# Corrections of shared segments by scans over 12x80 and one 80x80 matrix of chains, with rows, x and weights loaded at other times

## The chip, the cores and the metric

The kernel runs on one NeuronCore of a Trainium2 chip. The metric is the device time of one execution in microseconds (us). TensorE is called PE, VectorE DVE, ScalarE ACT, GpSimd POOL and SyncE SP.

## The reference, cut to what matters

```python
h = layernorm(x)                                  # 10000 x 768, 12 heads of 64
ft = einsum('nhd,ed->nhe', h, W_fc)
e = leaky_relu(a1[src] + a2[dst])                 # 10000 edges, sorted by dst
m = segment_max(e, dst); ee = exp(e - m[dst])
alpha = ee / segment_sum(ee, dst)[dst]
agg = segment_sum(alpha[:, :, None] * ft[src], dst)
x = x + relu(einsum('nhd,ed->nhe', h, W_res) + agg)
u = rms_norm(layernorm(x)); logits = slots . l2_normalize(u)
y = softmax over tokens (logits) ^T u             # 64 slots
y = fc2[slot](gelu(fc1[slot](y) + b1)) + b2
x = x + softmax over slots (logits) y
```

## The kernel before, in words

Each engine has its own program, written out by hand, and they meet by semaphores. Rows are taken in tiles of 128: 79 tiles of nodes (the last has 16 rows) and 80 tiles of edges. There are four stages.

1. Statistics: every tile of x is loaded, normalised and multiplied; rows `node_rows` and a small `node_table` go to DRAM.
2. Edges, in 20 groups of four tiles. POOL gathers the source rows (line 582) into a ring of 16 tiles, DVE and PE make the softmax weights of each segment within the tile and the weighted sums (lines 1384 and 794), ACT copies each tile's rows to `zo` (`rows_out`), and SP stores them to `seg_rows` (line 450). A row of `seg_rows` is 768 sums, 12 sums of weights and 12 maxima, 792 floats. A segment that runs over the border of a tile is there in parts, one to each tile.
3. Corrections of these parts, then the node loop. SP loads into `rr` the last row of each of the 80 tiles (line 453); POOL gathers into `ff` the row in which each tile's first segment ends (line 593). DVE spreads the maxima into `bd` (80x960), PE broadcasts them (line 834), DVE adds the mask `chain`, reduces and subtracts (1433 to 1441), ACT takes the exponential (1121), PE transposes it head by head (840), DVE forms weights `bwT`, and PE multiplies them with `rr` head by head (844, 846: 24 products). DVE scales and adds (1452 to 1460), POOL scatters `ff` back (597), and `b_fix` counts its landing. Everything of the node loop waits for `b_fix`.
   The node loop (`walk` over laps of NU = 6 tiles) does for tile t: POOL gathers its rows of `seg_rows` into `agg` (line 615, `gather`), ACT normalises x into `hn` (`hh`), PE transposes it (`x_transposes`), ACT evicts it (`ev1`), PE multiplies by W_res (`x_products`, 899), DVE adds (`gat`, line 1516), makes x1, its statistics and `uu`, PE transposes that and makes slot logits. Groups of three tiles share a running softmax (`group_exp` on ACT, `group_scale` and `group_weights` on DVE). ACT's order for step t is `ev1(t+1)`, `hh(t+2)`, at every third tile from the fifth on `group_exp`, `ev3(t-1)`, `square(t-1)`. SP's `nodes_io` for step t is: from t = 6 on a wait for x1 of tile t-6, the load of x of tile t into `xn`, and from t = 3 on a store of x1 of tile t-3 (after a wait for it).
4. The slots' network on 32 weight loads of 1152 KB (`load_w`), and the mix back into x. RS = 8 of these loads and 16 small loads of biases (line 473) are issued by SP once `ff` has landed, before its wait for `b_fix`.

## Time and profile before

| | us |
|---|---|
| median of 3 runs | 1131.65 (1130.22 to 1133.78) |
| the profiled execution | 1133.47 |
| span of its trace | 1131.7 |
| PE busy | 927.7 (82%) |
| DVE busy | 839.8 (74%) |
| ACT busy | 572.1 (51%) |
| POOL busy | 448.8 (40%) |
| mean DMA rate | 274 GB/s |

The profiled execution lies 1.8 us above the median of the runs. Busy shares are means over stages that differ; the rows below are read by stage. Times in the rows count from the start of the span. In the rows a matmul of float32 is recorded as several instructions.

### The profile page before, as it was taken

The page shows a single profiled execution, that of the slowest core. Times are in us where ns is not written, and L with a number is a line of the kernel's source. Part 1 is how long each engine was busy: PE and PEld are TensorE (multiplying, and loading weights), DVE is VectorE, ACT ScalarE, POOL GpSimd, SP SyncE. Part 2 cuts the span into 40 slices and gives each one's busy share as a digit, 9 for nine tenths or more (in the row PEclk, how much of TensorE's full clock was granted, in tenths as well). Part 3 has the DMA queues.
Part 4 walks back from the last instruction along what each step waited for, and adds up shares of the span by engine and source line. Part 5 has one row for each costly group of instructions (what it writes and reads, how often), then busy time and mean ns, then how long its engine had stood idle before and what let it go on. Part 6 is the DMA issues. An engine that isn't in the chain of part 4 may idle for free.

```text
span 1131.7 us, 25001 instructions
## 1 busy us (share of the span) xinstructions
PE 927.7 (82%) x7795; PEld 739.6 (65%) x7795; DVE 839.8 (74%) x1693; ACT 572.1 (51%) x1125; POOL 448.8 (40%) x593
## 2 busy tenths in 40 slices
PE   1878888968799996389999999999999766577777
PEld 0877788855456563278888888888888554344444
DVE  4777788826588875279999999999999676375455
ACT  1666777734255553057667666676666321122111
POOL 1055622158688830155455444554445331000000
PEclk9999999969799998599999999999999888989888
DMA  3799999877999985976666565655554479999999
GB/s 134 229 310 312 309 324 330 296 246 230 331 365 363 371 312 216 342 239 207 221 197 197 190 199 186 196 189 183 184 185 159 170 283 398 396 360 414 414 414 379
DMA packets 121697, 310.60 MB, mean 274 GB/s; under 512 B 25836, under 2 KB 27272, under 8 KB 121642
## 3 DMA queue, kind: packets, MB, share of 16 engines
q1 hardware_dynamic: 87946, 236.09, 57.6%
q0 software_dynamic: 15488, 51.24, 14.8%
q10 hardware_dynamic: 18208, 22.57, 5.5%
q8 instruction: 31, 0.51, 0.2%
q14 instruction: 24, 0.20, 0.0%
HBM read 197.56 MB, written 127.09 MB: 287 GB/s over the span
## 4 chain that ended last, share of the span: by engine, by line
DVE 35%; PE 23%; issue 17%; DMA 14%; ACT 3%; POOL 3%; ACTq 2%; DVEq 2%; SPq 1%; POOLq 0%
DVE gat L1516 7%; DVE x L1519 7%; DMA xa<-x 6%; PE ps L991 4%; DMA out<-xo 4%; PE ps L794 3%; DVE bnn L1521 3%; DVE uu L1533 2%; DVE bnn L1522 2%; PE ps L974 2%; PE ps L734 2%; POOL xg L582 2%; PE ps L959 2%; PE ps L724 2%; DVE vv L1384 2%
## 5 line engine op out<-in xcount | busy, mean ns | idle before, releaser
L582 POOL DMA_INDIRECT xg<-node_rows,src_i x80 | 127.6, 1595 | 39.6 <-issue 26.6
L562 POOL DMA_INDIRECT tga<-node_table,dst_i x80 | 85.2, 1065 | 141.2 <-DMA node_table<-table 101.1
L899 PE MATMUL ps<-wres,hnT 128*128 128x128 f32 x948 | 120.6, 278 | 2.0 <-ACT hnT L1011 1.8
L724 PE MATMUL ps<-wfc,haT 128*128 128x132 f32 x948 | 120.6, 277 | 0.4 <-ACT table L1011 0.4
L1626 DVE TENSOR_TENSOR xo<-ps,xo 128x768 f32<-128x768 f32 x79 | 75.4, 957 | 58.2 <-PE ps L991 50.8
L615 POOL DMA_INDIRECT agg<-seg_rows,ixn x80 | 87.5, 1094 | 70.7 <-POOL ixn L612 64.8
L899 PEld LDWEIGHTS ps<-wres,hnT 128*128 128x128 f32 x948 | 113.3, 194 | 3.4 <-ACT hnT L1011 2.4
L862 PE MATMUL ps<-slT,uT 128*128 128x64 f32 x948 | 114.8, 271 | 0.9 <-ACT uT L1011 0.9
L724 PEld LDWEIGHTS ps<-wfc,haT 128*128 128x128 f32 x948 | 113.5, 191 | 0.6 <-issue 0.6
L862 PEld LDWEIGHTS ps<-slT,uT 128*128 128x128 f32 x948 | 112.1, 192 | 1.2 <-ACT uT L1011 1.1
L794 PE MATMUL ps<-vv,same 128*128 128x512 f32 x160 | 92.2, 659 | 13.3 <-DVE vv L1384 13.3
L1011 ACT ACTIVATE uT<-ps 128x768 f32<-128x768 f32 x79 | 63.6, 805 | 70.9 <-PE ps L905 70.9
L734 PE MATMUL ps<-ident,ha 128*128 128x128 f32 x474 | 70.1, 285 | 33.8 <-DVE ha L1297 33.2
L1011 ACT ACTIVATE exT<-ps 128x256 bf16<-128x256 f32 x79 | 29.1, 382 | 131.0 <-PE ps L1002 95.4
L1011 ACT ACTIVATE hnT<-ps 128x768 f32<-128x768 f32 x79 | 64.0, 810 | 60.7 <-PE ps L853 60.7
L1132 ACT ACTIVATE hn<-xn,table 128x768 f32<-128x768 f32 x80 | 81.4, 1019 | 24.3 <-DMA xn<-x 24.3
L1011 ACT ACTIVATE zo<-ps 128x768 f32<-128x768 f32 x80 | 64.8, 810 | 56.7 <-PE ps L795 55.2
L1516 DVE SCALAR_TENSOR_TENSOR gat<-agg,has_edge,ps 128x768 f32<-128x768 f32 x79 | 79.7, 1008 | 12.8 <-PE ps L899 9.2
L1533 DVE SCALAR_TENSOR_TENSOR uu<-x,mvn,wn 128x768 f32<-128x768 f32 x79 | 80.2, 1016 | 5.6
L991 PE MATMUL ps<-y_a,exT 128*128 128x512 bf16 (+1 forms) x158 | 56.5, 358 | 32.5 <-ACT exT L1011 24.8
L734 PEld LDWEIGHTS ps<-ident,ha 128*128 128x128 f32 x474 | 51.6, 143 | 46.1 <-DVE ha L1297 34.4
L853 PE MATMUL ps<-ident,hn 128*128 128x128 f32 x474 | 67.0, 278 | 15.5 <-ACT hn L1132 15.5
(246 smaller groups left out, 2025.6 us busy)
## 6 DMA issues: line engine op xcount, KB each, us to landing
wr<-w SPq DMA_DIRECT2D x32, 1152.0 KB, 13.9
seg_rows<-zo SPq DMA_DIRECT2D x80, 396.0 KB, 5.7
node_rows<-frow SPq DMA_DIRECT2D x78, 396.0 KB, 3.7
xn<-x SPq DMA_DIRECT2D x79, 384.0 KB, 3.4
xa<-x SPq DMA_DIRECT2D x78, 384.0 KB, 4.5
x_dram<-x SPq DMA_DIRECT2D x78, 384.0 KB, 2.6
out<-xo SPq DMA_DIRECT2D x78, 384.0 KB, 11.7
xo<-x_dram ACTq DMA_DIRECT2D x54, 384.0 KB, 13.2
```

Source lines behind the costliest of these rows:

```text
L562: g.indirect_dma_start(out=tga[:, k, :], out_offset=None, in_=node_table[:, :], in_offset=bass.IndirectOffsetOnAxis(ap=dst_i[:, k:k + 1], ...
L582: g.indirect_dma_start(out=xg[:, t % XR, :], out_offset=None, in_=node_rows[:, :], in_offset=bass.IndirectOffsetOnAxis(ap=src_i[:, t:t + 1 ...
L615: g.indirect_dma_start(out=agg[:, r, :], out_offset=None, in_=seg_rows[:, :], in_offset=bass.IndirectOffsetOnAxis(ap=ixn[:, r, :], axis=0) ...
L724: last = mm(bank(4 + 2 * b + c // 3, FC, c % 3 * FC), haT[:, b, c * P:(c + 1) * P], wfc[:, c, :], start=True, stop=True)
L734: last = tr(bank(2 * b, P, c * P), ha[:, b, c * P:(c + 1) * P], ident[:, :])
L794: mm(bank(2 * b), same[:, n % 2, j, :], vv[:, j, 0:512], start=True, stop=True)
L862: last = mm(bank(LOGITS[par], S, k * S), uT[:, c * P:(c + 1) * P], slT[:, c, :], start=(c == 0), stop=(c == C - 1))
L899: last = mm(bank(3, P, c * P), hnT[:, c * P:(c + 1) * P], wres[:, :], start=True, stop=True)
L991: last = mm(bank(2 * b, width, at), exT[:, b, e:e + P], y[:, at:at + width], start=(i == 0), stop=(i == len(parts) - 1))
L1011: return nc.scalar.activation(o, i, ACT.Copy)
L1516: v.scalar_tensor_tensor(gat[:, :], agg[:, r, 0:D], has_edge[:, bass.ds(st.t, 1)], bank(3, D), ALU.mult, ALU.add).then_inc(n_sum, 1)
L1533: v.scalar_tensor_tensor(uu[:, st.slot, :], x1[:, r, :], mvn[:, par, k, 0:1], wn[:, :], ALU.subtract, ALU.mult).then_inc(n_u, 1)
```

## The change

Corrections: a second product in the setup gives the first destinations of all tiles; from first and last destinations DVE makes two rows of borders `rc` (12x81 each) and a 0/1 matrix `chain` (80x80). After `ff` and `rr` have landed, PE transposes their maxima to 12x80 each, DVE finds the maximum of each shared segment by two scans along the 80 tiles, ACT takes one exponential of 12x160, PE transposes it back, DVE scales `rr` into `rs` (80x780), and PE makes one product of `chain` with it. DVE then makes four operations on `ff`, and POOL scatters it as before.

Movement: SP issues the six x loads of the first node tiles ahead of the stores of the edge stage. `rr` comes as one load of 76 rows when the stores of tiles 0 to 75 have landed, and as four loads of one row each, straight from `zo`, behind the stores of tiles 76 to 79. POOL's memsets of `agg` and its first three index copies, the memsets of DVE, and tile 0's `hh`, `x_transposes`, `ev1` and `x_products` stand before the wait for the corrections. Of the eight early weight loads three stay where they were; five, with the 16 bias loads, go into SP's node steps 3 to 5, behind the store of x1 there: two weights and six biases, two and six, one and four. The diff, cut (removed lines of the corrections are in the listing above):

```diff
@@ -94,6 +94,7 @@
+    EARLY_W = 3
...

-            for n in range(GROUPS):
-                for t in range(n * EG, (n + 1) * EG):
-                    sp.wait_ge(e_z, t + 1)
-                    sp.dma_start(seg_rows[t * P:(t + 1) * P, :], zo[:, t % 4, :]).then_inc(e_out[t % 4], 16)
-            for j in range(4):
-                sp.wait_ge(e_out[j], 16 * (ET // 4))
-            sp.dma_start(rr[:, :], seg_rows.rearrange("(k p) r -> k p r", p=P)[:, P - 1, :]).then_inc(b_in, 16)
+            for t in range(NU):
+                sp.dma_start(xn[:, t, :], x[t * P:(t + 1) * P, :]).then_inc(n_x[t], 16)
+
+            ahead = (GROUPS - 1) * EG
+            for t in range(ET):
+                if t == ahead:
+                    for j in range(4):
+                        sp.wait_ge(e_out[j], 16 * (ahead // 4))
+                    sp.dma_start(rr[0:ahead, :], seg_rows.rearrange("(k p) r -> k p r", p=P)[0:ahead, P - 1, :])\
+                        .then_inc(b_in, 16)
+                sp.wait_ge(e_z, t + 1)
+                sp.dma_start(seg_rows[t * P:(t + 1) * P, :], zo[:, t % 4, :]).then_inc(e_out[t % 4], 16)
+                if t >= ahead:
+                    sp.dma_start(rr[t:t + 1, :], zo[P - 1:P, t % 4, :]).then_inc(b_in, 16)


             def load_w(load):
             sp.wait_ge(b_ff, 16)
-            for load in range(RS):
+            for load in range(EARLY_W):
                 load_w(load)
-            for j in range(G):
-                for twin in range(2):
-                    at = j * GR + twin * QUADS
-                    for buf, vec in ((b1_sb, b1), (b2_sb, b2)):
-                        sp.dma_start(buf[at:at + QUADS, :], vec.rearrange("(i j) f -> j i f", j=G)[j])\
-                            .then_inc(f_in, 16)
-
-
-            sp.wait_ge(b_fix, 16)
+            biases = [(buf, vec, j, j * GR + twin * QUADS) for j in range(G) for twin in range(2)
+                      for buf, vec in ((b1_sb, b1), (b2_sb, b2))]
+
+            def load_bias(buf, vec, j, at):
+                sp.dma_start(buf[at:at + QUADS, :], vec.rearrange("(i j) f -> j i f", j=G)[j]).then_inc(f_in, 16)
+

             def store_x1(st):
@@ -483,9 +492,14 @@
             def nodes_io(st):
                 if st.after(NU):
                     sp.wait_ge(n_x1, st.t - 5)
-                sp.dma_start(xn[0:st.rows, st.slot, :], x[tile_rows(st), :]).then_inc(n_x[st.slot], 16)
+                    sp.dma_start(xn[0:st.rows, st.slot, :], x[tile_rows(st), :]).then_inc(n_x[st.slot], 16)
                 if st.after(3):
                     store_x1(st.shift(-3))
+                if isinstance(st.t, int) and 3 <= st.t < NU:
+                    for load in range(EARLY_W + 2 * (st.t - 3), min(RS, EARLY_W + 2 * (st.t - 2))):
+                        load_w(load)
+                    for i in range(6 * (st.t - 3), min(len(biases), 6 * (st.t - 2))):
+                        load_bias(*biases[i])

             walk(sp, FULL, NU, TAIL, nodes_io)
...
                                  in_offset=bass.IndirectOffsetOnAxis(ap=first_end[:, 0:1], axis=0)).then_inc(b_ff, 16)
-            g.wait_ge(b_dve, 22)
-            g.wait_ge(b_in, 16)
-            g.indirect_dma_start(out=seg_rows[:, :], in_=ff[:, :], in_offset=None,
-                                 out_offset=bass.IndirectOffsetOnAxis(ap=first_end[:, 0:1], axis=0)).then_inc(b_fix, 16)
-
-
-            g.wait_ge(b_fix, 16)
-
-            for i in range(3):
-                g.memset(agg[:, i, :], 0.0).then_inc(n_zero, 1)
-
-            def gather(st, first):
-                r, u = st.ring(3), st.t
-                if not first:
-                    g.wait_ge(n_sum, u - 2)
-                    g.wait_ge(n_ag[r], 16 * st.div(3))
-                    g.sem_inc(go, 1)
-                g.tensor_copy(ixn[:, r, :], pos_i[:, bass.ds(u, 1)]).then_inc(n_ix, 1)
-                g.wait_ge(n_ix, u + 1)
+            def index(st):
+                g.tensor_copy(ixn[:, st.ring(3), :], pos_i[:, bass.ds(st.t, 1)]).then_inc(n_ix, 1)
+
+            def fetch(st):
+                r = st.ring(3)
+                g.wait_ge(n_ix, st.t + 1)
                 g.sem_inc(go, 1)
                 g.indirect_dma_start(out=agg[:, r, :], out_offset=None, in_=seg_rows[:, :],
                                      in_offset=bass.IndirectOffsetOnAxis(ap=ixn[:, r, :], axis=0),
                                      bounds_check=ET * P - 1, oob_is_err=False).then_inc(n_ag[r], 16)
+
+            def gather(st):
+                g.wait_ge(n_sum, st.t - 2)
+                g.wait_ge(n_ag[st.ring(3)], 16 * st.div(3))
+                g.sem_inc(go, 1)
+                index(st)
+                fetch(st)
+
+            g.wait_ge(e_z, ET)
+            for i in range(3):
+                g.memset(agg[:, i, :], 0.0).then_inc(n_zero, 1)
+            g.wait_ge(b_dve, B_POS)
+            for t in range(3):
+                index(Step(t, 0, t, P))
+
+            g.wait_ge(b_dve, B_END)
+            g.sem_inc(go, 1)
+            g.indirect_dma_start(out=seg_rows[:, :], in_=ff[:, :], in_offset=None,
+                                 out_offset=bass.IndirectOffsetOnAxis(ap=first_end[:, 0:1], axis=0)).then_inc(b_fix, 16)

             def norms(q, par, tiles, first):

...
                 if k == 2 and st.after(5):
                     keep(st.div(3) - 1, (st.slot // NG + 1) % 2, NG)
-            g.wait_ge(b_dve, 6)
             g.wait_ge(n_zero, 3)
-            gather(Step(0, 0, 0, P), True)
-            gather(Step(1, 0, 1, P), True)
+            g.wait_ge(b_fix, 16)
+            for t in range(3):
+                fetch(Step(t, 0, t, P))
             walk(g, FULL, NU, TAIL, node_step)
             norms(QL, QL % 2, 1, False)
...
             pe.wait_ge(s_dve, 6)
-            mm(ps[0:ET, 7 * 512 + 256:7 * 512 + 256 + ET], sel_last[:, :], dst_f[:, :], start=True, stop=True)\
-                .then_inc(s_pe, 1)
+            mm(ps[0:ET, 7 * 512 + 256:7 * 512 + 256 + ET], sel_last[:, :], dst_f[:, :], start=True, stop=True)
+            mm(ps[0:ET, 7 * 512 + 256 + ET:7 * 512 + 256 + 2 * ET], ident[:, 0:1].broadcast_to([P, ET]), dst_f[:, :],
+               start=True, stop=True).then_inc(s_pe, 1)
...
             tr(bank(7, ET, 256), pos_f[:, :], ident[0:ET, 0:ET]).then_inc(b_pe, 1)
-            pe.wait_ge(b_dve, 7)
-            HH = H // 2
-            for i in range(2):
-                last = mm(ps[0:ET, i * 512:i * 512 + HH * ET], ones[0:ET, 0:ET],
-                          bd[:, i * HH:(i + 1) * HH, :].rearrange("j h k -> j (h k)"), start=True, stop=True)
-            last.then_inc(b_pe, 1)
-            pe.wait_ge(b_act, 1)
-            for h in range(H):
-                at = (2 + h // HH) * 512 + (h % HH) * ET
-                last = tr(ps[0:ET, at:at + ET], be[:, h, :], ident[0:ET, 0:ET])
-            last.then_inc(b_pe, 1)
-            pe.wait_ge(b_dve, 15)
-            for h in range(H):
-                mm(ps[0:ET, 4 * 512 + h * DH:4 * 512 + (h + 1) * DH], bwT[:, h, :], rr[:, h * DH:(h + 1) * DH],
-                   start=True, stop=True)
-                last = mm(ps[0:ET, 6 * 512 + h:6 * 512 + h + 1], bwT[:, h, :], ones[0:ET, 0:1], start=True, stop=True)
-            last.then_inc(b_pe, 1)
-
...
                 if k == 2 and st.after(5):
                     group_back(st.div(3) - 1, NG, P)

-            pe.wait_ge(b_fix, 16)
+            pe.wait_ge(e_z, ET)
             x_transposes(Step(0, 0, 0, P))
             x_products(Step(0, 0, 0, P))
+
+
+            pe.wait_ge(b_in, 16 * 5)
+            pe.wait_ge(b_ff, 16)
+            pe.wait_ge(b_dve, B_POS)
+            tr(ps[0:H, M_AT:M_AT + ET], rr[:, D + H:ROW], ident[0:ET, 0:ET])
+            tr(ps[0:H, M_AT + ET:M_AT + 2 * ET], ff[:, D + H:ROW], ident[0:ET, 0:ET]).then_inc(b_pe, 1)
+            pe.wait_ge(b_act, 1)
+            pe.wait_ge(b_dve, B_DIF)
+            for i in range(2):
+                last = tr(ps[0:ET, W_AT + i * H:W_AT + (i + 1) * H], m_exp[:, i * ET:(i + 1) * ET], ident[0:H, 0:H])
+            last.then_inc(b_pe, 1)
+            pe.wait_ge(b_dve, B_ROWS)
+            mm(ps[0:ET, Z_AT:Z_AT + 512], chain[:, :], rs[:, 0:512], start=True, stop=True)
+            mm(ps[0:ET, Z_AT + 512:Z_AT + D + H], chain[:, :], rs[:, 512:D + H], start=True, stop=True).then_inc(b_pe, 1)
+
+
             walk(pe, FULL, NU, TAIL, node_step)
             last_step = Step(FULL, FULL // NU, 0, P)
...

-            act.wait_ge(b_dve, 12)
-            nc.scalar.activation(be[:, :, :], bm[:, :, :], ACT.Exp).then_inc(b_act, 1)
-            act.wait_ge(b_dve, 13)
...
                     square(back, back.slot // NG % 2)
-            act.wait_ge(b_fix, 16)
+            act.wait_ge(e_sc, GROUPS)
             hh(Step(0, 0, 0, P))
+            ev1(Step(0, 0, 0, P))
             hh(Step(1, 0, 1, P))
-            ev1(Step(0, 0, 0, P))
+            act.wait_ge(b_dve, B_DIF)
+            nc.scalar.activation(m_exp[:, :], m_dif[:, :], ACT.Exp).then_inc(b_act, 1)
             walk(act, FULL, NU, TAIL, node_step)
             last_step = Step(FULL, FULL // NU, 0, P)
...
             dve.wait_ge(s_pe, 3)
-            link(v.tensor_scalar(chain[:, :], ps[0:ET, 7 * 512 + 256:7 * 512 + 256 + ET], e_dstf[:, 0:1], None,
-                                 ALU.is_equal))
-            link(v.tensor_tensor(e_eq[:, 0:ET], tri[:, :], ident[0:ET, 0:ET], ALU.add))
-            link(v.tensor_scalar(e_eq[:, 0:ET], e_eq[:, 0:ET], -1.0, 1.0, ALU.mult, ALU.add))
-            link(v.tensor_tensor(chain[:, :], chain[:, :], e_eq[:, 0:ET], ALU.mult))
-            link(v.tensor_scalar(chain[:, :], chain[:, :], -1.0, BIG, ALU.add, ALU.mult))
+            last_at, first_at = 7 * 512 + 256, 7 * 512 + 256 + ET
+            link(v.scalar_tensor_tensor(chain[:, :], ps[0:ET, first_at:first_at + ET], e_dstf[:, P - 1:P], tri[:, :],
+                                        ALU.is_equal, ALU.mult))
+            link(v.tensor_copy(lastr[:, :], ps[0:H, last_at:last_at + ET]))
+            dve.wait_ge(s_edge_pad, 4)
+            link(v.tensor_tensor(rc[:, 0, 1:ET], ps[0:H, last_at + 1:last_at + ET], lastr[:, 0:ET - 1], ALU.not_equal))
+            link(v.tensor_tensor(rc[:, 1, 0:ET - 1], ps[0:H, first_at + 1:first_at + ET], lastr[:, 0:ET - 1],
+                                 ALU.not_equal))
+            link(v.tensor_scalar(rc[:, :, :], rc[:, :, :], -BIG, None, ALU.mult))
...
             link(v.tensor_scalar(has_edge[:, :], pos_i[:, :], float(1 << 19), None, ALU.is_lt))
-
-
-            dve.wait_ge(b_fix, 16)
             v.memset(ysum[:, :], 0.0).then_inc(g_ya, 1)
             v.memset(nneg[:, 1, :], BIG).then_inc(g_init, 1)
             v.memset(lrun[:, :], 0.0).then_inc(g_init, 1)
+            link(v.memset(m_in[:, ET - 1:ET], -BIG))
+            link(v.memset(m_end[:, 0:1], -BIG))
+
+            mT, fT = ps[0:H, M_AT:M_AT + ET], ps[0:H, M_AT + ET:M_AT + 2 * ET]
+            dve.wait_ge(b_pe, 3)
+            link(v.tensor_tensor(m_in[:, 0:ET - 1], fT[:, 1:ET], rc[:, 1, 0:ET - 1], ALU.add))
+            link(v.tensor_tensor(m_all[:, :], mT, m_in[:, :], ALU.max))
+            link(v.tensor_tensor_scan(m_fwd[:, :], rc[:, 0, 0:ET], m_all[:, :], -BIG, ALU.add, ALU.max))
+            link(v.tensor_tensor_scan(m_seg[:, ::-1], rc[:, 0, ET:0:-1], m_fwd[:, ::-1], -BIG, ALU.add, ALU.max))
+            link(v.tensor_tensor(m_end[:, 1:ET], m_seg[:, 0:ET - 1], rc[:, 1, 0:ET - 1], ALU.add))
+            v.tensor_tensor(m_dif[:, 0:ET], mT, m_seg[:, :], ALU.subtract)
+            link(v.tensor_tensor(m_end[:, :], fT, m_end[:, :], ALU.max))
+            link(v.tensor_tensor(m_dif[:, ET:2 * ET], fT, m_end[:, :], ALU.subtract))
+
+            dve.wait_ge(b_in, 16 * 5)
+            dve.wait_ge(b_ff, 16)
+            dve.wait_ge(b_pe, 4)
+            wl, fl = rs[:, D:D + H], ff[:, D:D + H]
+
+            def by_head(rows):
+                return rows[:, 0:D].rearrange("k (h d) -> k h d", h=H)
+
+            link(v.tensor_tensor(wl, ps[0:ET, W_AT:W_AT + H], rr[:, D:D + H], ALU.mult))
+            link(v.tensor_tensor(by_head(rs), by_head(rr), wl.unsqueeze(2).broadcast_to([ET, H, DH]), ALU.mult))
+            link(v.tensor_tensor(fl, ps[0:ET, W_AT + H:W_AT + 2 * H], fl, ALU.mult))
+            link(v.tensor_tensor(by_head(ff), by_head(ff), fl.unsqueeze(2).broadcast_to([ET, H, DH]), ALU.mult))
+            dve.wait_ge(b_pe, 5)
+            link(v.scalar_tensor_tensor(btot[:, :], ps[0:ET, Z_AT + D:Z_AT + D + H], 1.0e-30, fl, ALU.max, ALU.add))
+            link(v.reciprocal(btot[:, :], btot[:, :]))
+            link(v.tensor_tensor(ff[:, 0:D], ps[0:ET, Z_AT:Z_AT + D], ff[:, 0:D], ALU.add))
+            link(v.tensor_tensor(by_head(ff), by_head(ff), btot[:, :].unsqueeze(2).broadcast_to([ET, H, DH]), ALU.mult))
+
+
+            dve.wait_ge(b_fix, 16)
             dve.wait_ge(g_init, 2)
             dve.wait_ge(g_ya, 1)
```

## Rows read from the trace of the kernel before

**Rows 1.** Stretches: length, busy PE, PEld, DVE, ACT, POOL; clock, DMA share, GB/s.

```profile
440.00:486.00 46.00, 16.44 (x84) 12.93 (x85) 11.48 (x24) 4.16 (x6) 7.72 (x11) 0.52 0.86 299
486.00:836.00 350.00, 337.18 (x2826) 299.35 (x2825) 325.54 (x560) 241.80 (x403) 179.49 (x312) 1.00 0.61 197
```

**Rows 2.** DVE in order of time, corrections and first node tiles (start us, us).

```profile
427.93 0.42 DVE L1366 TENSOR_TENSOR_SCAN smax<-flagT,pmax 48x128 f32<-48x128 f32 x1
428.38 0.28 DVE L1371 TENSOR_TENSOR dif<-ps,smax 48x128 f32<-48x128 f32 x1
...
458.74 0.17 DVE L1450 TENSOR_TENSOR bcf<-bcf,ff 80x12 f32<-80x12 f32 x1
...
468.06 0.95 DVE L1460 TENSOR_TENSOR ff<-ff,bz 80x768 f32<-80x768 f32 x1
469.05 0.20 DVE L1461 TENSOR_SCALAR has_edge<-pos_i 128x80 f32<-128x80 int32 x1
476.81 0.38 DVE L1465 MEMSET ysum<- 128x384 f32 x1 [7.57 <-DMA seg_rows<-ff,first_end]
...
486.38 1.01 DVE L1516 SCALAR_TENSOR_TENSOR gat<-agg,has_edge,ps 128x768 f32<-128x768 f32 x1 [9.18 <-PE ps L899]
```

**Rows 3.** SP's queue in order of time.

```profile
447.00 14.14 SPq L459 DMA_DIRECT2D wr<-w  x8
461.19 9.90 SPq L473 DMA_DIRECT2D b_sb<-b  x16
```

**Rows 4.** DMA issues by line: KB each, median us from issue to landing.

```profile
agg<-seg_rows,ixn POOLq DMA_INDIRECT x80, 4.1
...
rr<-seg_rows SPq DMA_DIRECT2D x1, 247.5 KB, 2.8
...
b_sb<-b SPq DMA_DIRECT2D x8, 6.0 KB, 8.5
...
ff<-seg_rows,first_end POOLq DMA_INDIRECT x1, 3.5
seg_rows<-ff,first_end POOLq DMA_INDIRECT x1, 7.3
```

**Rows 5.** Stretches: weights landing, the end of an idle PE.

```profile
450.00:470.00 20.00, 8.70 (x61) 8.02 (x60) 9.03 (x16) 1.11 (x2) 0.71 (x1) 0.50 1.05 394
...
488.00:490.00 2.00, 2.00 (x18) 2.00 (x18) 1.78 (x5) 0.85 (x1) 0.84 (x2) 1.00 0.42 157
```

**Rows 6.** Waits from 256 to 300 us: in total, times, longest.

```profile
DVE sc L1330 <- DMA xg<-node_rows,src_i: 9.6, 1, 9.6
```

**Rows 7.** PE in order of time.

```profile
446.83 3.49 PE L834 MATMUL ps<-bd,ones 80*80 80x480 f32 x4 [5.75 <-DVE bd L1428]
...
480.82 1.51 PE L853 MATMUL ps<-ident,hn 128*128 128x128 f32 x6 [15.50 <-ACT hn L1132]
...
483.23 2.93 PE L899 MATMUL ps<-wres,hnT 128*128 128x128 f32 x12 [0.90 <-ACT hnT L1011]
...
487.99 1.60 PE L899 MATMUL ps<-wres,hnT 128*128 128x128 f32 x12 [0.90 <-ACT hnT L1011]
```

**Rows 8.** POOL in order of time.

```profile
480.06 1.07 POOL L615 DMA_INDIRECT agg<-seg_rows,ixn  x1 [0.91 <-POOL ixn L612]
...
489.59 1.03 POOL L615 DMA_INDIRECT agg<-seg_rows,ixn  x1 [1.16 <-issue]
```

**Rows 9.** DVE in the node loop: the additions of tiles 4 and 6, group_scale.

```profile
503.92 1.01 DVE L1516 SCALAR_TENSOR_TENSOR gat<-agg,has_edge,ps 128x768 f32<-128x768 f32 x1
...
512.45 0.19 DVE L1493 SCALAR_TENSOR_TENSOR lrun<-lrun,cc,dsum 64x1 f32<-64x1 f32 x1
...
514.28 1.00 DVE L1516 SCALAR_TENSOR_TENSOR gat<-agg,has_edge,ps 128x768 f32<-128x768 f32 x1
```

**Rows 10.** ACT at the first node tiles: `hh` and an eviction.

```profile
487.83 1.02 ACT L1132 ACTIVATE hn<-xn,table 128x768 f32<-128x768 f32 x1
...
492.06 0.81 ACT L1011 ACTIVATE uT<-ps 128x768 f32<-128x768 f32 x1
```

61 lines of the change are left out of this document (15 added, 46 removed).

## The prediction

> **What bounds the kernel now.** I read the stages first: in the node loop DVE is busy 325.5 of 350 us and PE 337.2, at full clock; between the edges and it lie 46 us in which no engine is busy for more than 16.4 us and the granted clock is 0.52, the lower of the two levels [rows 1]. The reader is to see a chain there, not a busy engine. DVE's order of time shows its ends: its last operation of the corrections ends at 469.25, the scatter lands at about 476.6 (DVE idle 7.57 us for it), and the first addition of the node loop, gat(0), starts at 486.38 after 9.18 us of waiting for PE [rows 2]. SP issues the first weight at 447.00, the moment `ff` has landed [rows 3]. So 22.3 us of corrections, 7.3 of scatter and 9.8 of restart, 39.4 us, stand between `ff` and gat(0), and all of it is on the path: the loop behind it has hardly any slack. Last I read the DMAs and the queue of SP, because weights, scatter, x and `agg` share them [rows 3, 4].
>
> **Part 1, the start of the edges.** The setup exchanges five small DVE operations for five of the same kind, and one more PE product: 0, with 0.2 us either way from one operation of 0.20 [rows 2]. Six x loads, 2.36 MB, now go out as the first gathers do. At the 394 GB/s that DMA reaches when it is full [rows 5] that is 6.0 us of transfer, and the first gathers come up to that much later. What hides it: DVE later stands 9.6 us waiting for the gathers of the fifth group [rows 6], which POOL has issued at its own pace, so a delay of the first four groups ends in that gap. I take +0.5, bounds 0 and +6.0 (if the fifth group's gathers are late as well). If that cover were gone the whole 6.0 would count.
>
> **Part 2, the last rows.** `rr` no longer follows the last store, but `ff` does, and it landed after `rr` did, so nothing is gained by `rr` itself. The bulk of 76 rows is now queued ahead of the stores of tiles 76 to 79, and SP waits for store 75 before it. Spread like other loads it costs 0.24 MB at 394 GB/s, 0.6 us; the whole landing of `rr` took 2.8 us [rows 4, 5], the upper bound on how long a store can stand behind it. The lower bound is 0. I take +1.0, nearer the transfer. The Trainium skill (DMA: Bandwidth & Descriptors, on why a DMA increments its semaphore by 16) says that a load is divided over the largest number of engines up to 16 that divides its outer dimension: 76 rows would go over 4 engines, where 80 went over 16, and the last store's shares on these four would come about 2 us later by an estimate from that rule; the sum would be 1 us worse. No row here shows it.
>
> **Part 3, the corrections.** From the landing of `ff`:
> - two transposes on PE: 0.6, from a sixth each of the 1.51 us that six took at the lower clock [rows 7], and a start.
> - eight DVE operations on 12 rows. The scan of 48x128 takes 0.42, its subtraction 0.28, an operation on 80x12 takes 0.17 [rows 2]. For 80 columns I take 0.30 for each scan and 0.24 for the six others, 0.03 between them: 2.3. Bounds: all at 0.17, 1.6; all as for 128 columns, 2.8.
> - the exponential: 0.4. Two transposes back: 0.55.
> - DVE forms `wl` (0.17) and `rs` (0.95), with gaps and start 1.3 [rows 2].
> - one product of 780 columns: at the lower clock 960 columns took 3.49, so 2.84, 2.9 with the start; at the higher 768 took 1.60, so 1.6 [rows 7]. PE has stood idle for most of 10 us, so I take 2.9. The two operations on `fl` and `ff`, 1.2 us, lie under it.
> - four DVE operations, two of 12 columns at 0.17 to 0.25 and two of 768 at 0.95 [rows 2], with gaps 2.5.
>
> The sum is 10.6, where 22.3 were: -11.7 (bounds -10.5 and -13.5).
>
> **Part 4, the scatter.** It took 7.3 us with the weights flowing; the gather of as many rows in the other direction took 3.5 with nothing else in the queues [rows 4]. Three weights are 3.5 MB, 9.0 us at 394 GB/s [rows 5], so they are in by about 457.5 and the scatter starts at 458.7 (447.0 + 1.0 + 10.6). I take 3.5: -3.8, bounds 0 and -4.4.
>
> **Part 5, the restart.** Before, `b_fix` was followed by memsets, an index copy, the x load, `hh`, six transposes, `ev1` and 2.93 us of products before gat(0) [rows 7, 8]. Now all of that is done during the corrections, where ACT and PE stand idle, and only the fetch is left. It lands 4.1 us after its issue in the median [rows 4]; with empty queues I take 3.6, and 0.6 for its start (0.91 stood before the first issue [rows 8]): 4.2 for 9.8, -5.6, bounds -4.6 and -6.5. The cover of part 5 is the wait for the corrections; without it, the 9.8 would come back. The clock is now likely low when PE starts on tile 1: its products take 2.93, not 1.60, still within the 4.4 us that one of the first tiles takes (503.92 - 486.38 over four [rows 2, 9]); I give +0.5.
>
> Parts 1 to 5: 0.5 + 1.0 - 11.7 - 3.8 - 5.6 + 0.5 = -19.1. gat(0) then starts at T = 486.4 - 19.6 (the last 0.5 falls behind it), about 467.
>
> **Part 6, five weights in the node loop.** This is where something is given back. SP issues W3 to W7 (5.90 MB), 16 biases (0.44 MB) and the stores of tiles 0 to 2 (1.18 MB) from x1(0) on, that is T + 2.0, and then x of tile 6 (0.39 MB), for which `hh(6)` waits. SP's own time is no limit: the 24 issues took 24 us because the queue was full [rows 3], and with fewer in flight they are short. But the queue gives out its loads in order: a bias of 6 KB landed 8.5 us after its issue, behind weights [rows 4]. So x(6) lands when 7.9 MB ahead of and with it are through, beside five fetches of `agg` on the other queue, 2.0 MB: 9.9 MB at 394 GB/s are 25.2 us. From T + 3.0 that is T + 28.2. When is it wanted? Undisturbed, gat(6) starts 27.9 us after gat(0) (514.28 - 486.38) [rows 2, 9]. Ahead of it, in ACT's and PE's order, lie hh(6) 1.0, ev3(3) 0.8, transposes(6) 1.5 at the lower clock [rows 7], half of it at the higher, ev1(6) 0.8, hh(7) 1.0 [rows 10], an exponential of 0.6 by my estimate from its three times 128 columns, then 1.8 from group_scale to gat(6) on DVE (512.45 to 514.28 [rows 9]): 6.8 with the higher clock, 7.6 with gaps, 8.6 when the clock has fallen in the wait and the products behind are slow too. gat(6) then starts at T + 36.8, 8.9 us late. Behind `hh(6)` on ACT stand ev3(3), square(3) and group_exp; PE waits for ev3, DVE for group_exp. The stores x1(1) and x1(2) queue behind weights too, but the ring of three gives them until tiles 4 and 5. The fetch of `agg` for tile 3 was issued 3.2 us after gat(0) began and is wanted 9.9 later, at three tiles of 4.4 [rows 2, 8, 9]; the scatter's 7.3 under full load says that they pass. Bounds of part 6: with no fall of the clock and one fetch of `agg` fewer ahead 6.9 (1.0 each off); with slower biases and stores 12. I take +8.9. If nothing is late it is 0.
>
> **Sum.** -19.1 + 8.9 = -10.2. Against the profiled execution, 1133.5, that is 1123.3; it lies 1.8 above the median of the runs, so for the median I say 1121.4.
>
> **The rivals.**
> 1. *The queue is no limit* (chance 0.22): x(6) lands by T + 20, because the weights are spread over three steps. For it: in the node loop DMA runs at only 0.61 of its time [rows 1]. Against: 5.9 MB in 13 us alone are 450 GB/s. It gives 1131.65 - 19.1 = 1112.5.
> 2. *The x loads push the whole edge stage* (0.08): the fifth group's gathers come 6 us late too; -10.2 + 5.5 gives 1127.
> 3. *The corrections do not get their empty queue* (0.07): the scatter still takes 7.3 and the fetch its full 5; the change then does not do part 4: -10.2 + 4.6 gives 1126.
> 4. *Slower* (0.05): after the wait for x(6) PE comes back at the lower clock and stays there. PE is busy for 0.96 of the node loop [rows 1], so a tile of 4.65 us (27.9 over six) would take nearly twice as long, some 4 us lost for each. From the third such tile on the gain of 10.2 is gone; a lap of six tiles gives -10.2 + 24, 1145. Against it: the clock was back at 1.00 by 488, when PE had been busy since 483 [rows 5, 7].
>
> The forecast has the other 0.58, with a range of its own of 1117 to 1126. The range over all, 1110.5 to 1127, reaches below rival 1 and takes in rivals 2 and 3. A measurement of this kernel can tell about 0.3%, 3.4 us, from no change. Faster by more: the forecast, rival 1 and nearly all of 2 and 3, 0.92; within: 0.04; slower: 0.04.
>
> **What would show it.** Right if DVE's eight small operations take 2.3 us and one exponential stands between them and `wl`; if the scatter's landing falls from 7.3 to about 3.5; if gat(0) starts near 467; if `hn` on ACT has one wait of several us for x near 485 to 495 and the clock falls there; if the gap of 9.6 us in the edges has shrunk by what the x loads took. Wrong if tiles 3 to 7 follow each other at 4.4 to 5.5 us (rival 1), if gat(0) minus the end of the edges is over 30 us, or if the stage of the edges itself is longer.

## The result and the profile after

The changed kernel takes 1123.07 us (median of 10 runs, 1119.39 to 1126.62), the kernel before 1130.36 us beside it (10 runs, 1128.3 to 1134.86): ratio 0.9931, 95% interval 0.9909 to 0.9953. That is 7.3 us, 0.7%, faster. The profiled execution took 1122.43 us with a span of 1120.5, 11.2 less than the span before.

The first view is again that of the stretches, with the columns of [rows 1].

```profile
440.00:466.00 26.00, 6.13 (x20) 3.43 (x19) 6.46 (x16) 2.06 (x3) 7.45 (x11) 0.57 0.54 182
466.00:508.00 42.00, 28.22 (x199) 27.13 (x200) 27.23 (x43) 17.93 (x29) 16.78 (x23) 0.72 0.84 312
508.00:836.00 328.00, 318.60 (x2668) 280.88 (x2668) 304.59 (x529) 226.07 (x380) 165.67 (x294) 1.00 0.59 192
440.00:442.00 2.00, 1.24 (x6) 0.94 (x5) 0.00 (x0) 0.00 (x0) 0.00 (x0) 0.66 0.25 99
...
468.00:496.00 28.00, 18.00 (x146) 17.17 (x144) 22.65 (x36) 10.89 (x16) 14.22 (x20) 0.80 1.00 365
494.00:496.00 2.00, 0.00 (x0) 0.00 (x0) 0.00 (x0) 0.00 (x0) 0.20 (x1) 0.50 1.04 416
```

The stage without a busy engine, 46 us in [rows 1], is now 26 us. A new stretch stands behind it, in which PE is busy for 28.2 of 42 us at a mean clock of 0.72 while DMA is busy for 0.84 of the time, and for all of it from 468 to 496. From 508 on the node loop is as it was.

DVE in order of time shows the corrections, and gat(0), gat(5) and gat(6), as [rows 2] and [rows 9] did:

```profile
447.85 0.23 DVE L1455 TENSOR_TENSOR m_in<-ps,rc 12x79 f32<-12x79 f32 x1 [10.26 <-PE ps L944]
...
448.38 0.31 DVE L1457 TENSOR_TENSOR_SCAN m_fwd<-rc,m_all 12x80 f32<-12x80 f32 x1
...
449.75 0.23 DVE L1462 TENSOR_TENSOR m_dif<-ps,m_end 12x80 f32<-12x80 f32 x1
450.83 0.17 DVE L1472 TENSOR_TENSOR rs<-ps,rr 80x12 f32<-80x12 f32 x1 [0.86 <-PE ps L948]
...
455.04 0.17 DVE L1477 SCALAR_TENSOR_TENSOR btot<-ps,ff 80x12 f32<-80x12 f32 x1 [1.86 <-PE ps L952]
...
456.49 0.95 DVE L1480 TENSOR_TENSOR ff<-ff,btot 80x768 f32<-80x768 f32 x1
466.12 1.01 DVE L1532 SCALAR_TENSOR_TENSOR gat<-agg,has_edge,ps 128x768 f32<-128x768 f32 x1 [8.68 <-DMA agg<-seg_rows,ixn]
...
490.27 1.01 DVE L1532 SCALAR_TENSOR_TENSOR gat<-agg,has_edge,ps 128x768 f32<-128x768 f32 x1 [1.36 <-DMA x_dram<-x]
...
502.58 0.21 DVE L1509 SCALAR_TENSOR_TENSOR lrun<-lrun,cc,dsum 64x1 f32<-64x1 f32 x1 [9.25 <-ACT cc L1165]
507.21 1.01 DVE L1532 SCALAR_TENSOR_TENSOR gat<-agg,has_edge,ps 128x768 f32<-128x768 f32 x1
```

The eight small operations end at 449.98, 2.1 us after the first began. gat(0) no longer waits for PE but for the fetch, as forecast. Behind gat(5) DVE stands still for 9.25 us, because ACT does. The last eviction of the edges and `hh` of tile 6 on ACT:

```profile
434.69 0.81 ACT L1032 ACTIVATE zo<-ps 128x768 f32<-128x768 f32 x1 [0.37 <-PE ps L817]
...
496.73 1.03 ACT L1147 ACTIVATE hn<-xn,table 128x768 f32<-128x768 f32 x1 [12.76 <-DMA xn<-x]
```

POOL: the gather of `ff`, the scatter, the fetch for tile 0.

```profile
443.75 0.93 POOL L608 DMA_INDIRECT ff<-seg_rows,first_end  x1 [37.90 <-DMA seg_rows<-zo]
458.31 0.96 POOL L637 DMA_INDIRECT seg_rows<-ff,first_end  x1 [11.11 <-DVE ff L1480]
462.22 1.04 POOL L617 DMA_INDIRECT agg<-seg_rows,ixn  x1 [2.95 <-issue]
```

SP's queue, at the end of the edges and at the weights (start, time to issue all of the row):

```profile
432.92 0.26 SPq L460 DMA_DIRECT2D rr<-seg_rows  x1
433.22 0.33 SPq L463 DMA_DIRECT2D seg_rows<-zo  x1
433.59 0.86 SPq L465 DMA_DIRECT2D rr<-zo  x1
...
437.38 0.52 SPq L463 DMA_DIRECT2D seg_rows<-zo  x1
...
468.55 1.20 SPq L471 DMA_DIRECT2D wr<-w  x2
469.79 3.17 SPq L485 DMA_DIRECT2D b_sb<-b  x6
...
474.63 5.30 SPq L485 DMA_DIRECT2D b_sb<-b  x6
...
486.00 0.37 SPq L495 DMA_DIRECT2D xn<-x  x1
```

And DMA landings, as in [rows 4]:

```profile
agg<-seg_rows,ixn POOLq DMA_INDIRECT x80, 3.8
...
b_sb<-b SPq DMA_DIRECT2D x8, 6.0 KB, 9.8
...
ff<-seg_rows,first_end POOLq DMA_INDIRECT x1, 3.5
seg_rows<-ff,first_end POOLq DMA_INDIRECT x1, 3.0
```

From these rows and their counterparts of before the profiled executions can be set against each other, point by point. "The last eviction" is the start of ACT's last copy into `zo`. All durations are in us:

| stretch | before | after | difference |
|---|---|---|---|
| statistics, up to the first edge operation | 234.64 | 232.72 | -1.9 |
| edges, up to the last eviction | 204.83 | 201.97 | -2.9 |
| last eviction to the issue of `ff` | 4.00 | 9.06 | +5.1 |
| issue of `ff` to gat(0) | 42.91 | 22.37 | -20.5 |
| gat(0) to gat(6) | 27.90 | 41.09 | +13.2 |
| gat(6) to gat(8) | 10.67 | 11.56 | +0.9 |
| gat(8) to the last addition | 360.83 | 360.89 | +0.1 |
| last addition to the end of the span | 245.9 | 240.8 | -5.1 |

The statistics and the last stretch run the same instructions in both kernels, and the last one lies between 240.8 and 245.9 us in all executions profiled here; I read no effect of the change in them. The rest: 20.5 won, 18.3 given back in two places and 0.9 more between gat(6) and gat(8), the edges open.

### The profile page after: what moved, and what is told of

Its sections match the earlier page's. It is cut to its first block, busy times and chain, and to the rows that moved or that the text cites. A ratio compares the mean times of both kernels' runs of the same rounds, so it can differ in the third digit from the quotient of the medians.

```text
span 1120.5 us, 24899 instructions
## 1 busy us (share of the span) xinstructions
PE 916.3 (82%) x7741; PEld 735.0 (66%) x7741; DVE 836.9 (75%) x1695; ACT 570.8 (51%) x1124; POOL 451.6 (40%) x594
## 4 chain that ended last, share of the span: by engine, by line
DVE 26%; PE 10%; issue 10%; DMA 7%; SPq 1%; ACTq 1%; DVEq 1%; POOL 0%; ACT 0%; POOLq 0%
DVE gat L1532 6%; DVE x L1535 6%; DMA out<-xo 5%; PE ps L1012 3%; DVE bnn L1537 3%; PE ps L995 3%; DVE uu L1549 2%; DVE bnn L1538 2%; PE ps L980 2%; DMA xo<-x_dram 2%; ACTq L1228 1%; DVE gmax L1499 1%; DVE mvn L1543 1%; SPq L485 1%; DMA xn<-x 1%
## 5 line engine op out<-in xcount | busy, mean ns | idle before, releaser
L597 POOL DMA_INDIRECT xg<-node_rows,src_i x80 | 131.1, 1639 | 35.3 <-issue 23.8
L903 PE MATMUL ps<-wres,hnT 128*128 128x128 f32 x948 | 122.8, 281 | 12.0 <-DVE gat L1532 11.1
L903 PEld LDWEIGHTS ps<-wres,hnT 128*128 128x128 f32 x948 | 115.8, 197 | 12.6 <-issue 11.4
L1032 ACT ACTIVATE haT<-ps 128x768 f32<-128x768 f32 x79 | 63.8, 808 | 27.9 <-PE ps L756 27.6
## 6 DMA issues: line engine op xcount, KB each, us to landing
wr<-w SPq DMA_DIRECT2D x32, 1152.0 KB, 12.7
out<-xo SPq DMA_DIRECT2D x78, 384.0 KB, 11.9
```

What stands on the lines that cost most here:

```text
L597: g.indirect_dma_start(out=xg[:, t % XR, :], out_offset=None, in_=node_rows[:, :], in_offset=bass.IndirectOffsetOnAxis(ap=src_i[:, t:t + 1 ...
L903: last = mm(bank(3, P, c * P), hnT[:, c * P:(c + 1) * P], wres[:, :], start=True, stop=True)
L1032: return nc.scalar.activation(o, i, ACT.Copy)
```

## The experiments

Three questions: what holds x(6) back, what makes the last rows cost 5.1 us, and whether the x loads at the start changed the edges. All kernels are the changed one with the edit shown; the diffs leave out how often `b_in` is counted and how the laps of SP's node steps are unrolled. Every ratio is to the kernel before, timed on the same chip, with its 95% interval. "Stage", "rows", "restart" and "tiles" are the second to fifth stretch of the table, from the profiled execution of each.

**One load of all the last rows, behind the stores.**

```diff
-                if t == ahead:
-                    for j in range(4):
-                        sp.wait_ge(e_out[j], 16 * (ahead // 4))
-                    sp.dma_start(rr[0:ahead, :], seg_rows.rearrange("(k p) r -> k p r", p=P)[0:ahead, P - 1, :])\
-                        .then_inc(b_in, 16)
...
-                if t >= ahead:
-                    sp.dma_start(rr[t:t + 1, :], zo[P - 1:P, t % 4, :]).then_inc(b_in, 16)
+            for j in range(4):
+                sp.wait_ge(e_out[j], 16 * (ET // 4))
+            sp.dma_start(rr[:, :], seg_rows.rearrange("(k p) r -> k p r", p=P)[:, P - 1, :]).then_inc(b_in, 16)
```

> The changed kernel, but rr is loaded as before the change: one load of 80 rows once all 80 stores have landed; no load of rr among the stores. Theory A (the bulk of 76 rows and the single rows hold up the last stores: POOL's gather of ff started 9.1 us after the last eviction, 4.0 before the change): that distance goes back to about 4.0 and the time falls by 4 to 5 us against the changed kernel, to about 1118. Rival B (the last store was late for another reason, for instance the x loads or the stage's own traffic): the distance stays near 9 and the time stays at 1123 or rises, since rr then lands after ff.

Measured: rows 5.54, restart 22.47, ratio 0.9919 (0.9889 to 0.9948), median 1122.09. Over all experiments the stretch took 7.94 to 9.06 us in the eight profiled executions that load the last rows as the changed kernel does (mean 8.5) and 4.01 to 5.77 in the four with this edit (mean 5.0): it removes 3.5 us there. The time that theory A forecast, 1118, did not come. What is left above the 4.00 of before lies in DMA. Behind the last store one engine's worth of transfers goes on alone:

```profile
437.50:438.90 1.40, 0.59 (x3) 0.59 (x3) 0.06 (x1) 1.40 (x2) 0.00 (x0) 0.58 0.06 25
```

A share of 0.06 is one engine of 16. In the kernel that also loads x three tiles ahead, with 5.77, the share is 0.08 for 1.5 us at the same place.

**The bulk of 76 rows in two loads of 64 and 12.**

```diff
-                    sp.dma_start(rr[0:ahead, :], seg_rows.rearrange("(k p) r -> k p r", p=P)[0:ahead, P - 1, :])\
-                        .then_inc(b_in, 16)
+                    for lo, hi in ((0, 64), (64, ahead)):
+                        sp.dma_start(rr[lo:hi, :], seg_rows.rearrange("(k p) r -> k p r", p=P)[lo:hi, P - 1, :])\
+                            .then_inc(b_in, 16)
```

> The changed kernel, but the bulk of 76 rows goes out as two loads of 64 and of 12 rows at the same place. Theory A1 (76 rows are put on 4 of the 16 DMA engines, whose queues then hold back the last stores' shares; 64 divides by 16 and 12 by 12): the DMA share of one quarter at the end of the stores vanishes and ff starts some 3 us earlier, about 6 us after the last eviction; time 1120. Rival A2 (SP's own order costs it: its wait for store 75 and the issues of single rows): ff starts no earlier, time 1123.

Measured: rows 6.88, restart 22.55, ratio 0.9934 (0.9914 to 0.9955), median 1125.12. First the end of the stores in the changed kernel, where `ff` is issued at 443.75:

```profile
440.00:440.50 0.50, 0.50 (x4) 0.50 (x4) 0.00 (x0) 0.00 (x0) 0.00 (x0) 0.50 0.26 102
441.00:441.50 0.50, 0.24 (x2) 0.00 (x0) 0.00 (x0) 0.00 (x0) 0.00 (x0) 0.64 0.28 109
442.00:442.50 0.50, 0.00 (x0) 0.00 (x0) 0.00 (x0) 0.00 (x0) 0.00 (x0) 1.00 0.06 20
```

and then in this one, where it is issued at 444.93:

```profile
441.20:443.20 2.00, 1.53 (x12) 1.42 (x12) 0.00 (x0) 1.33 (x2) 0.00 (x0) 1.00 0.87 341
443.20:443.70 0.50, 0.07 (x1) 0.00 (x0) 0.00 (x0) 0.00 (x0) 0.00 (x0) 1.00 0.60 227
443.70:444.90 1.20, 0.00 (x0) 0.00 (x0) 0.00 (x0) 0.00 (x0) 0.00 (x0) 1.00 0.00 0
```

With 76 rows in one load the transfers end at a share of 0.26 to 0.28, four engines of 16, for 2.5 us. With 64 and 12 there is no such tail: DMA is busy until it stops at about 443.6, and the rest is the 1.2 to 1.3 us of quiet that stand before `ff` in every profile here. The last stores, in the kernel before, the changed one and this one:

```profile
440.31 0.32 SPq L450 DMA_DIRECT2D seg_rows<-zo  x1
```

```profile
437.38 0.52 SPq L463 DMA_DIRECT2D seg_rows<-zo  x1
```

```profile
441.47 0.51 SPq L464 DMA_DIRECT2D seg_rows<-zo  x1
```

From the issue of that store to the issue of `ff` it is 3.2, 6.4 and 3.5 us, so the split takes back 2.9 of the 3.2 us that the tail costs. From the end of the last eviction to the issue of the store it is 0.0, 1.9 and 2.6 us: that is the order on SP, which has single rows of 0.74 to 0.86 us each to issue between the last stores. Theories A1 and A2 both hold, 3.2 and 1.9 of the 5.1 us. The split lost part of its gain to SP, and 1.6 us are left of it against the mean of 8.5 (1.1 to 2.2 over those eight); the ratio shows none of it.

**All weights early.**

```diff
-    EARLY_W = 3
+    EARLY_W = 8
...
+            for bias in biases:
+                load_bias(*bias)
...
-                    for i in range(6 * (st.t - 3), min(len(biases), 6 * (st.t - 2))):
-                        load_bias(*biases[i])
```

> The changed kernel, but all eight early weights and the 16 biases are issued where they were before the change, when ff has landed; none in the node steps. Theory C (the moved weights fill the queue ahead of x of tile 6 and cost 13 us there; kept early they cost 4.3 on the scatter and 1 to 2 on the fetches): the scatter takes about 7.3 us, gat(0) comes about 6 us later than in the changed kernel, the wait of 12.8 us for x is gone, gat(6) comes about 28 us after gat(0) instead of 41, and the time falls by 7 us to 1116. Rival D (the wait for x has another cause, such as the clock or the ring of x): it stays, and the time rises by 5 us to 1128.

Measured: restart 27.88 with a scatter of 5.9 and 14.21 us of waiting at gat(0), tiles 29.17, ratio 0.9857 (0.9821 to 0.9893), median 1117.59. It gives up 5.5 us ahead of gat(0) and wins 11.9 behind it: the stall belongs to the loads in the node loop, and theory C holds. The interval lies below that of the changed kernel (0.9909 to 0.9953), so to move the five weights and the biases was itself a loss: with all of them where they were, the same change gains 1.4%.

**The x loads at edge tile 68** instead of ahead of the edges.

```diff
-            for t in range(NU):
-                sp.dma_start(xn[:, t, :], x[t * P:(t + 1) * P, :]).then_inc(n_x[t], 16)
...
+                if t == 68:
+                    for i in range(NU):
+                        sp.dma_start(xn[:, i, :], x[i * P:(i + 1) * P, :]).then_inc(n_x[i], 16)
```

> The changed kernel, but the six early x loads go out ahead of the store of edge tile 68 instead of at the start of the edge stage. Theory E (the x loads at the start delay the first groups by 4 us, which shortens the idle time before the fifth group, so that PE's clock is back sooner: the edge stage was 2.9 us shorter): the wait for the fifth group's gathers goes back to 9.6 us, the sixth group's wait for PE from 3.0 to 5.5, and the edge stage is some 2.5 us longer; time 1125. Rival F (the 2.9 us are scatter between runs): the stage keeps its length, time 1123. If the x loads fill the queue among the last stores, these come later still.

Measured: stage 202.74, ratio 0.9949 (0.9927 to 0.9971), median 1127.18. DVE's wait for the fifth group's gathers, in this kernel and then in the changed one:

```profile
289.88 0.21 DVE L1350 TENSOR_TENSOR sc<-xg,tga 128x48 f32<-128x48 f32 x1 [8.21 <-DMA xg<-node_rows,src_i]
```

```profile
286.22 0.21 DVE L1350 TENSOR_TENSOR sc<-xg,tga 128x48 f32<-128x48 f32 x1 [4.92 <-DMA xg<-node_rows,src_i]
```

The wait does shrink with the x loads at the start (8.21 to 4.92; 9.6 before [rows 6]), but the stage is only 0.8 us longer without them, within what one code shows by itself (below). The sixth group's wait for PE is 3.4 us, where theory E had 5.5; its 2.5 us of the stage are not seen.

**x three tiles ahead**, and in each step before the store and the weights.

```diff
-                if st.after(NU):
-                    sp.wait_ge(n_x1, st.t - 5)
-                    sp.dma_start(xn[0:st.rows, st.slot, :], x[tile_rows(st), :]).then_inc(n_x[st.slot], 16)
                 if st.after(3):
+                    ahead, more = st.shift(3), not isinstance(st.t, int) or st.t + 3 <= FULL
+                    if more:
+                        rows = TAIL if isinstance(st.t, int) and st.t + 3 == FULL else P
+                        sp.wait_ge(n_x1, st.t - 2)
+                        sp.dma_start(xn[0:rows, ahead.slot, :], x[bass.ds(ahead.t * P, rows), :])\
+                            .then_inc(n_x[ahead.slot], 16)
                     store_x1(st.shift(-3))
```

> The changed kernel, but in SP's node steps the load of x runs three tiles ahead: step t loads x of tile t+3, as soon as x1 of tile t-3 has freed its slot, and ahead of that step's weights. The same bytes move. Theory C (x of tile 6 waits in the queue behind the five weights): ACT's wait of 12.8 us for x vanishes, gat(6) comes 28 to 32 us after gat(0) instead of 41, the time falls by 9 to 12 us, to a ratio of about 0.984 to the kernel before. Rival G (DMA as such is short: five weights need 15 us wherever x stands): something else waits as long, the stores of x1 or the fetches of agg, and gat(6) still comes 37 us or more after gat(0).

Measured: no wait of ACT for x, tiles 35.65, ratio 0.9884 (0.9851 to 0.9916), median 1119.91. From its waits between 462 and 515 us:

```profile
DVE gat L1537 <- DMA x_dram<-x: 6.4, 2, 4.0
```

So x itself is on time, but the stores of x1, which free the ring of three, now stand behind the weights: about half of the stall moves there. This lies between theory C (28 to 32 us) and rival G (37 or more).

**The weights one for two tiles**, at steps 3, 5, 7, 9 and 11, and four biases in each of steps 12 to 15.

```diff
-                if isinstance(st.t, int) and 3 <= st.t < NU:
-                    for load in range(EARLY_W + 2 * (st.t - 3), min(RS, EARLY_W + 2 * (st.t - 2))):
-                        load_w(load)
-                    for i in range(6 * (st.t - 3), min(len(biases), 6 * (st.t - 2))):
+                if isinstance(st.t, int) and 3 <= st.t < 13 and st.t % 2:
+                    load_w(EARLY_W + st.t // 2 - 1)
+                if isinstance(st.t, int) and 12 <= st.t < 16:
+                    for i in range(4 * (st.t - 12), 4 * (st.t - 11)):
                         load_bias(*biases[i])
```

> The changed kernel, but the five later weights go into SP's steps 3, 5, 7, 9 and 11, one each, and the 16 biases into steps 12 to 15, four each; x is loaded as in the changed kernel. Theory C: one weight of 1.18 MB over two tiles leaves the queue short enough; no wait for x above 3 us, gat(6) 28 to 31 us after gat(0), ratio about 0.985. Rival G: the same total stall, spread over tiles 5 to 13, and a ratio that stays near 0.993.

Measured: tiles 28.63 (27.90 before), ratio 0.9829 (0.9805 to 0.9853), median 1112.35. ACT at `hh(6)`:

```profile
483.56 1.03 ACT L1152 ACTIVATE hn<-xn,table 128x768 f32<-128x768 f32 x1 [1.93 <-DMA xn<-x]
```

12.76 us of waiting have become 1.93. Spread, the same bytes cost 0.7 us up to gat(6) and 0.4 from gat(8) on (361.24 for the 360.83 of before).

**Only the biases late**, the weights as in the changed kernel.

```diff
-                    for i in range(6 * (st.t - 3), min(len(biases), 6 * (st.t - 2))):
+                if isinstance(st.t, int) and 12 <= st.t < 16:
+                    for i in range(4 * (st.t - 12), 4 * (st.t - 11)):
                         load_bias(*biases[i])
```

> The changed kernel, but only the 16 small bias loads are taken out of steps 3 to 5 and put into steps 12 to 15; the five weights stay. If the biases' share is their bytes (0.44 MB, about 1.1 us), x of tile 6 lands 1 us sooner after gat(0) and gat(6) comes at 40 us. If SP's own time for 16 issues (12 us in the changed kernel, 0.5 to 0.9 each) is what makes x late, x of tile 6 is issued 8 us sooner and lands 4 us sooner or more, gat(6) at 36 to 37 us, ratio 0.989.

Measured: tiles 37.52, a wait of 10.0 us for x(6), ratio 0.9894 (0.9868 to 0.992), median 1120.89. The 16 biases cost 3.6 of the 41.1 us; their 0.44 MB at 394 GB/s [rows 5] are 1.1. x of tile 6 is issued 7.2 us sooner after gat(0), 12.7 for 19.9, but lands only 2.8 sooner, since its own issue now waits in the full queue:

```profile
482.49 3.48 SPq L495 DMA_DIRECT2D xn<-x  x1
```

**The two remedies with the one load of last rows.** The edit is the first diff on top of that of x three tiles ahead,

```diff
+                        sp.wait_ge(n_x1, st.t - 2)
...
+            sp.dma_start(rr[:, :], seg_rows.rearrange("(k p) r -> k p r", p=P)[:, P - 1, :]).then_inc(b_in, 16)
```

> x loaded three tiles ahead as in the run x_ahead, and rr loaded as one load of 80 rows after all stores, as before the change. The two effects lie one behind the other, so they should add: 3.5 us less than x_ahead, ratio about 0.981 to the kernel before. If one hides the other, the sum is missed by as much.

and on top of that of the spread weights.

```diff
+                    load_w(EARLY_W + st.t // 2 - 1)
...
+            sp.dma_start(rr[:, :], seg_rows.rearrange("(k p) r -> k p r", p=P)[:, P - 1, :]).then_inc(b_in, 16)
```

> The weights spread over steps 3 to 11 and the biases over 12 to 15, as in the run w_spread, and rr loaded as one load of 80 rows after all stores, as in rr_all. The two effects lie one behind the other on the path: ff starts 5.5 to 6 us after the last eviction instead of 8 to 9, gat(6) comes 28.6 us after gat(0). The sum is 3 us below w_spread, ratio about 0.980 to the kernel before. If the gain of rr_all is only in the profile's scatter, the ratio stays at 0.983.

Measured: rows 5.77 and 4.01, tiles 35.60 and 31.25; ratios 0.9873 (0.9843 to 0.9902), median 1119.18, and 0.983 (0.9806 to 0.9855), median 1113.08. The rows are 2.4 and 3.9 us shorter in the profiles than without the edit, but the ratios hardly differ from 0.9884 and 0.9829. The intervals of all three pairs of kernels with and without it overlap, so its worth in the total is not resolved; the sums that were forecast, 0.981 and 0.980, were both missed. In the profile of the second the 3.9 us of the rows stand against 2.6 more in the tiles: gat(1) to gat(2) took 5.7 for 4.4, and x of tile 8 was waited for 3.2 us.

**Tile 0's work behind the corrections**, as before the change.

```diff
             pe.wait_ge(e_z, ET)
-            x_transposes(Step(0, 0, 0, P))
-            x_products(Step(0, 0, 0, P))
...
+            pe.wait_ge(b_fix, 16)
+            x_transposes(Step(0, 0, 0, P))
+            x_products(Step(0, 0, 0, P))
```

(`hh(0)`, `ev1(0)` and `hh(1)` on ACT move likewise.)

> The changed kernel, but ACT and PE do tile 0's hh, transposes, ev1 and products, and hh(1), only after the corrected rows have landed, as before the change; x is there early. Part 5 of the prediction (the restart is short because these lie under the corrections): from the landing to gat(0) there are then hh 1.0, transposes 1.5, ev1 0.8 and products 2.9 with gaps, 7.2 us, where the changed kernel has 4.8; gat(0) comes 2.4 us later, time 1125. Rival H (the fetch of agg alone sets the restart, and nothing is gained by the early work on tile 0): no later, 1123. PE works just before tile 1, so its clock may be back sooner and give up to 1 us back.

And on the same chip **the changed kernel once more**, without an edit.

> The changed kernel itself, on the same chip as the two others, for their comparison: ratio 0.993 within its interval; from the last eviction to the start of ff 8 to 9 us, gat(6) 41 us after gat(0), and a length of the edge stage between 201 and 205 us, which so far changed from run to run with the time at which PE's clock came back in groups 5 and 6.

Measured: 0.9965 (0.9943 to 0.9987), median 1126.55, against 0.9944 (0.9922 to 0.9966), median 1126.17. The two intervals overlap. From the issue of the first fetch to gat(0) it is 5.90 us with late work and 4.03 with early work (2.4 more were forecast), but to gat(2) 14.67 and 14.41. PE at tile 1's products in the kernel with late work, and then at those of tiles 1 and 2 in the changed kernel again:

```profile
463.72 1.60 PE L903 MATMUL ps<-wres,hnT 128*128 128x128 f32 x12 [0.90 <-ACT hnT L1032]
```

```profile
460.73 2.90 PE L903 MATMUL ps<-wres,hnT 128*128 128x128 f32 x12 [11.19 <-DVE gat L1532]
...
467.14 2.77 PE L903 MATMUL ps<-wres,hnT 128*128 128x128 f32 x12
```

With the work behind the corrections PE is back at its higher clock by tile 1's products; with it ahead, PE comes from 11.2 us of idle time and here ran tiles 1 and 2 at the lower. Of the 1.9 us of gat(0) all but 0.3 are given back by gat(2) here. The first execution of the changed kernel kept them (12.67 from the fetch to gat(2)), since its tile 2 had the higher clock again. The early work is thus worth 0.3 us or 2.0, and in the total neither is resolved.

The changed kernel again had its stage at 198.49 us, below the 201 to 205 that were expected, its rows at 7.95 and its tiles at 41.77.

**All three edits**: x three tiles ahead, weights and biases spread, one load of last rows.

```diff
+                        sp.wait_ge(n_x1, st.t - 2)
...
+                    load_w(EARLY_W + st.t // 2 - 1)
...
+            sp.dma_start(rr[:, :], seg_rows.rearrange("(k p) r -> k p r", p=P)[:, P - 1, :]).then_inc(b_in, 16)
```

> The three edits together: x loaded three tiles ahead in the node steps, the five weights in steps 3, 5, 7, 9 and 11 and the biases in steps 12 to 15, rr as one load after all stores. In w_spread and w_spread_rr ACT still waits 5 to 8 us in all for x; here it should wait for none, with gat(6) 28 us after gat(0). If these waits are on the path the ratio to the kernel before falls to 0.980; if DVE has slack for them, it stays at 0.983.

Measured: rows 4.66, tiles 30.20 with no wait for x or x1, ratio 0.9797 (0.9769 to 0.9825), median 1108.93 (1104.97 to 1112.07). It has the lowest ratio of all, though its interval overlaps that of the spread weights alone. The tiles took 30.2 for the 28 that were forecast; 1.6 of it is gat(1) to gat(2) at the lower clock. It beats both kernels: 2.0% under the one before.

## Why the prediction was right, and where its terms were off

The forecast was 1121.4 with a range of its own of 1117 to 1126; measured 1123.07. Its mechanism is what the traces show: a chain cut short ahead of gat(0), and a stall at `hh(6)` that gives part of it back.

- **Part 1** fell in its reason for +0.5, without harm: the edges show no cost of the x loads, and the wait that was to cover them did shrink. Rival 2 is out: it needed a stage of 204.83 + 5.5 = 210.3, and none was over 205.5. The wait was 3.1 to 4.9 us in all twelve executions with x early and 8.2 and 9.6 in the two without; why it is shorter with x early is not shown.
- **Part 2** is a mis-sized term: +1.0 forecast, +5.1 measured, above its upper bound of 2.8. The bound took the price of one store behind the bulk; it had neither the tail on four engines, 3.2 us, nor SP's issues of single rows, 1.9. This term carried gat(0) past one of the marks that I had set: it began 30.6 us after the last eviction's end at 435.50, where I had called over 30 wrong. The rule of the Trainium skill that I weighed there (DMA: Bandwidth & Descriptors, on why a DMA increments its semaphore by 16) agrees with the trace: the share of 0.25 from 440 to 442 is four engines of 16, and with 64 and 12 rows it is gone, with 2.9 us at the last store where the estimate had about 2.
- **Part 3**: 11.1 us from the landing of `ff` to the issue of the scatter (443.75 + 3.5 to 458.31) for 10.6; the eight operations 2.1 for 2.3, the product 3.0 up to DVE's next operation for 2.9, the last four operations 2.4 for 2.5. Up to DVE's end at 457.44 it is 10.2. What was missing is 0.87 us between DVE's end and POOL's issue.
- **Part 4**: the scatter 3.0 for 3.5. Rival 3 is out. That it needs an empty queue is shown by the run with all weights early: 5.9.
- **Part 5**: from the landing of the scatter to gat(0) 4.8 for 4.2. The 0.5 for the low clock at tile 1 was 0 in this execution and 1.6 us (gat(1) to gat(2) 6.00 for 4.39) in the other.
- **gat(0)** began at 466.12, forecast about 467. This is closer than the parts: part 2 was 4.1 too small and parts 3 to 5 together 0.6, but the statistics came out 1.9 and the edges 3.4 shorter than forecast, which nothing here ties to the change.
- **Part 6** is the second mis-sized term: +8.9 forecast, +13.2 measured, above the bound of 12. Of the 4.3 us missing, 2.4 are the landing of x(6), at T + 30.6 for T + 28.2: 10.2 MB (28 us at 365 GB/s) for the 9.9 MB that I had counted at 394 GB/s. The landing is steady, T + 30.3 to T + 31.2 in the six executions that issue x and weights so. Late biases bring it to T + 27.8, and cost 3.6 us together where I had 1.1. The other 1.9 are the way from `hh(6)` to gat(6), 10.5 for 8.6, at the lower clock: transposes 1.54, logits 2.66, transposes of u 1.49, products 2.77. Rival 1 is out, and the spread weights show what it would have been: a ratio of 0.9829, 1112.35 us where it said 1112.5. Rival 4 is out: the clock was 1.00 on the mean from 508 on. The forecast had nothing for the 0.9 us between gat(6) and gat(8). Its own terms, at most 4.6 won by an emptier queue (rival 3) and 8.9 lost here, already said that the five weights should stay where they were, and the run with all weights early bears that out.

The two terms missed 8.4 us. That the total was still 1.7 us off lies in the edges, the statistics and the last stretch (-9.9 together in the profiled execution), which the forecast had at +0.5, and in the median, which fell by 7.3 where the profiled executions differ by 11.0. Against the 7.3 the forecast of 10.2 is 2.9 too much; 1.3 of that is hidden since the kernel before had a median of 1130.36 this time and not 1131.65. The time was thus right in part by luck: two terms too small, and scatter the other way.
